# Gathering the rows of a graph stage by pair of edge tiles instead of by item, with places read from a table

### What is the reference?

```python
q = (feat @ Wq.T + bq).reshape(n, 8, 32)
k = (feat @ Wk.T + bk).reshape(n, 8, 32)
v = (feat @ Wv.T + bv).reshape(n, 8, 32)
score = einsum('ehd,ehd->eh', q[edge_dst], k[edge_src])
score = clip(score / sqrt(32), -10.0, 10.0)
ex = exp(score - segment_max(score, edge_dst)[edge_dst])
alpha = ex / segment_sum(ex, edge_dst)[edge_dst]
wv = segment_sum(alpha[:, :, None] * v[edge_src], edge_dst)
x = feat + wv @ Wp.T + bp
# then a feed-forward net, a mixture of 8 experts, three more
# graph attention layers, an MLP and a second mixture of experts
```

### Which lines change?

The gathers go by pair: 208 pairs of tiles are gathered, 416 indirect DMAs in place of 464, and a pair shared by several items stays in its place of the ring until its last item is weighed. So the place of an item is no longer its number modulo 12. The stage that prepares the items now also makes three small tables: the place of each item, the number of pairs that must have landed for it, and the last item of each pair. VectorE reads the place and the number ahead of the multiply and the place again ahead of the weighing, and addresses the ring by a register. SyncE waits for each pair's landing and passes it on in one semaphore, and passes on the freeing of places to GpSimd in another. The loads of the destination rows move from SyncE's queue to ScalarE's.

```diff
 GB = PAIRS // 2
+PLACES = 12
+AHEAD = 4
...
+        self.tables = sb("tables", [P, ITEMS + 8], I32)
+        self.item_tile = self.tables[0:1, :]
+        self.item_need = self.tables[32:33, 0:ITEMS]
+        self.item_place = self.tables[64:65, 0:ITEMS]
+        self.pair_done = self.tables[96:97, 0:PAIRS]
+        self.pair_src = sb("pair_src", [P, 2 * PAIRS], I32)
         self.src_of = sb("src_of", [P, SUBP], I32)
...
+        reached, turns = ph.sb("reached", [P, PAIRS]), ph.sb("turns", [P, ITEMS], I32)
...
+            nc.tensor.matmul(k.ps[4][:, 0:PAIRS], k.ones[0:TILES - 1, :], reached[0:TILES - 1, :], start=True, stop=True)
...
+            for s in range(2):
+                for b in range(2):
+                    nc.tensor.transpose(k.ps[2][:, (2 * s + b) * GB:(2 * s + b + 1) * GB], src[0:GB, b, s * P:(s + 1) * P], k.ident[0:GB, 0:GB])
...
+            c(v.tensor_scalar(reached[0:TILES - 1, :], iota_k[0:TILES - 1, 0:PAIRS], k.ps[0][0:TILES - 1, 0:1], None, ALU.is_ge))
...
+            c.mark(v.tensor_scalar(k.item_need[:], pair_of[32:33, :], 1.0, None, ALU.add))
+            c.mark(v.scalar_tensor_tensor(k.pair_done[:], iota_k[96:97, 0:PAIRS], 1.0, k.ps[4][96:97, 0:PAIRS], ALU.add, ALU.add))
+            c(v.tensor_scalar(turns[:], pair_of[:], float(-(-65536 // PLACES)), None, ALU.mult))
+            c(v.tensor_scalar(turns[:], turns[:], 16, None, ALU.arith_shift_right))
+            c(v.scalar_tensor_tensor(k.item_place[:], turns[64:65, :], float(-PLACES), pair_of[64:65, :], ALU.mult, ALU.add))
...
+            v.tensor_copy(k.pair_src[:].rearrange("p (b g s) -> p s b g", b=2, s=2),
+                          k.ps[2][:, 0:4 * GB].rearrange("p (s b g) -> p s b g", s=2, b=2))
...
-    RING = 12
+    RING = PLACES
     S = 4
     SH = 6
-    BATCHES = RING // 4
+    LEAD = 5
+    BATCHES = 3
     W = C + HEADS0
...
+        landed, freed = ph.sem("landed"), ph.sem("freed")
...
         @block.sync
         def _(sp):
-            def load(b, slot):
-                sp.dma_start(dst_row[:, slot, :], item_rows(k.dst_rows, 4 * b, 4)).then_inc(row_in[slot], 16)
-
-            for slot in range(BATCHES):
-                load(slot, slot)
-            turns, over = divmod(ITEMS // 4 - BATCHES, BATCHES)
-            with sp.Fori(0, turns) as i:
-                for slot in range(BATCHES):
-                    sp.wait_ge(hot_t_made, i * RING + (4 * slot + 4 + SH))
-                    load(i * BATCHES + (BATCHES + slot), slot)
-            for slot in range(over):
-                sp.wait_ge(hot_t_made, turns * RING + 4 * slot + 4 + SH)
-                load(turns * BATCHES + BATCHES + slot, slot)
+            for j in range(PAIRS):
+                sp.wait_ge(gathered[j % RING], (j // RING + 1) * 32)
+                sp.sem_inc(landed, 1)
+                i = j + AHEAD - RING
+                if 0 <= i < PAIRS - RING:
+                    done = sp.value_load(k.pair_done[0:1, i:i + 1], min_val=1, max_val=ITEMS)
+                    sp.wait_ge(weighted, done + S)
+                    sp.sem_inc(freed, 1)
 
         @block.gpsimd
         def _(pool):
 
-            for t in range(ITEMS):
-                r = t % RING
-                if t >= RING:
-                    pool.wait_ge(weighted, S + t - RING + 1)
+            for j in range(PAIRS):
+                r = j % RING
+                if j >= RING:
+                    pool.wait_ge(freed, j - RING + 1)
                 for s in range(2):
                     nc.gpsimd.indirect_dma_start(rows[:, r, s, :], None, k.kv_table,
-                                                 bass.IndirectOffsetOnAxis(ap=k.src_of[:, 2 * t + s:2 * t + s + 1], axis=0)
+                                                 bass.IndirectOffsetOnAxis(ap=k.pair_src[:, 2 * j + s:2 * j + s + 1], axis=0)
                                                  ).then_inc(gathered[r], 16)
-                if t == 1:
+                if j == 1:
                     nc.gpsimd.memset(k.acc[:, :, 0:W], 0.0).then_inc(cleared, 1)
 
         @block.scalar
@@ -753,6 +770,12 @@
             act.sem_inc(hot_t_made, SH)
             act.sem_inc(exped, S)
             act.sem_inc(hot_made, S)
+
+            def load(t, r, i):
+                if r % 4 == 0:
+                    if not isinstance(t, int) or t >= 4 * BATCHES:
+                        act.wait_ge(hot_t_made, t - 4 * BATCHES + 4 + SH)
+                    act.dma_start(dst_row[:, r // 4, :], item_rows(k.dst_rows, t, 4)).then_inc(row_in[r // 4], 16)
 
             def one_hot_t(t, r, i):
                 act.wait_ge(row_in[r // 4], (i + 1) * 16)
@@ -784,7 +807,7 @@
 
             act.wait_ge(consts, 2)
             act.activation(warm[:], one_col[:], ACT.Exp)
-            ringed(act, ITEMS, RING, [one_hot_t, None, None, None, None, None, exps_and_one_hot])
+            ringed(act, ITEMS, RING, [load] + [None] * (LEAD - 1) + [one_hot_t, None, None, None, None, None, exps_and_one_hot])
...
             def multiply(t, r, i):
-                dve.wait_ge(gathered[r], (i + 1) * 32)
+                at = dve.value_load(k.item_place[0:1, bass.ds(t, 1)], min_val=0, max_val=RING - 1)
+                need = dve.value_load(k.item_need[0:1, bass.ds(t, 1)], min_val=1, max_val=PAIRS)
+                dve.wait_ge(landed, need)
                 dve.wait_ge(q_made, ready(t, SH))
                 dve.wait_ge(reduced, t + S - 1)
-                v.tensor_tensor(prod[:, r % 2], psq[r % S][:, 0:2 * C].rearrange("p (s c) -> p s c", s=2), rows[:, r, :, 0:C], ALU.mult
-                                ).then_inc(multiplied, 1)
+                v.tensor_tensor(prod[:, r % 2], psq[r % S][:, 0:2 * C].rearrange("p (s c) -> p s c", s=2),
+                                rows[:, bass.ds(at, 1), :, 0:C].rearrange("p a s c -> p (a s) c"), ALU.mult).then_inc(multiplied, 1)
...
             def weigh(t, r, i):
+                at = dve.value_load(k.item_place[0:1, bass.ds(t, 1)], min_val=0, max_val=RING - 1)
                 dve.wait_ge(summed, free(t))
                 dve.wait_ge(exped, ready(t, S))
                 e = out_rows[:, r % S, :, C:W].rearrange("p s (h o) -> p s h o", o=1).to_broadcast([P, 2, HEADS0, HD0])
                 v.tensor_tensor(out_rows[:, r % S, :, 0:C].rearrange("p s (h d) -> p s h d", d=HD0),
-                                rows[:, r, :, C:2 * C].rearrange("p s (h d) -> p s h d", d=HD0), e, ALU.mult
+                                rows[:, bass.ds(at, 1), :, C:2 * C].rearrange("p a s (h d) -> p (a s) h d", d=HD0), e, ALU.mult
                                 ).then_inc(weighted, 1)
 
```

More of the change, by code:

```diff
@@ L172, in __init__ @@
         self.acc = sb("acc", [P, TILES, ACCW], F32)
-        self.item_tile = sb("item_tile", [1, ITEMS + 8], I32)
+        self.tables = sb("tables", [P, ITEMS + 8], I32)
[4 more added lines that the diff above has]
+        self.pair_src = sb("pair_src", [P, 2 * PAIRS], I32)
         self.src_of = sb("src_of", [P, SUBP], I32)
@@ L251, in _ @@
             v.memset(k.ones[:], 1.0)
-            v.memset(k.item_tile[:], 0)
+            v.memset(k.tables[:], 0)
             dve.wait_ge(base, 2)
```

### What did one profiled run look like?

The page is one execution under the profiler, slowest core; times in us unless marked ns, Lnnn a source line. Parts: engine busy times, 40 slices in busy tenths (PEclk is TensorE's granted clock), DMA queues, the critical chain, the costliest instruction groups (busy, mean ns, idle before and its releaser), DMA issues. The chain is left out here.

```text
span 4427.3 us, 74536 instructions
## 1 busy us (share of the span) xinstructions
PE 3523.6 (80%) x18686; PEld 2737.4 (62%) x18687; DVE 2869.7 (65%) x8633; ACT 2020.8 (46%) x6637; POOL 2022.6 (46%) x2092
## 2 busy tenths in 40 slices
PE   5788887895999567999868799976666677659995
PEld 3455555684888546777545678755544444448884
DVE  4688888546122358998766899876798776761112
ACT  0588887321222127888743689874321100212221
POOL 0577775000222115777720577773277777002221
PEclk9899999995999788999989899998788766859997
DMA  2577776344777757887752788775465433225556
GB/s 85 182 229 228 228 230 189 111 150 110 260 266 259 278 190 268 257 278 241 207 167 98 271 257 285 239 208 171 151 200 170 150 111 99 69 83 193 185 183 225
DMA packets 353514, 859.07 MB, mean 194 GB/s; under 512 B 52389, under 2 KB 162828, under 8 KB 344588
## 3 DMA queue, kind: packets, MB, share of 16 engines
q0 software_dynamic: 144384, 455.22, 33.4%
q1 hardware_dynamic: 208780, 399.80, 27.0%
HBM read 770.02 MB, written 84.81 MB: 193 GB/s over the span
## 5 line engine op out<-in xcount | busy, mean ns | idle before, releaser
L1868 POOL DMA_INDIRECT h<-h_table,src_of x944 | 906.4, 960 | 771.8 <-PE ps L1906 445.3
L1882 PE MATMUL ps<-h,gat_layer_hot 128*128 128x261 f32 (+1 forms) x3136 | 863.8, 421 | 198.7 <-DVE gat_layer_hot L2116 69.4
L1882 PEld LDWEIGHTS ps<-h,gat_layer_hot 128*128 128x128 f32 x3136 | 602.9, 204 | 378.1 <-issue 160.5
L1971 ACT ACTIVATE h<-h,gat_shared 128x128 f32<-128x128 f32 x1872 | 580.4, 389 | 61.8 <-DMA h<-h_table,src_of 61.5
L745 POOL DMA_INDIRECT edges_rows<-kv_table,src_of x464 | 459.0, 989 | 262.4 <-POOLq L211 121.6
L1868 POOL DMA_INDIRECT x<-h_table,src_of x448 | 429.4, 958 | 136.5 <-issue 129.8
L1032 ACT ACTIVATE acc<-ps,moe_experts_b 128x256 f32<-128x256 f32 (+1 forms) x512 | 201.3, 444 | 614.8 <-PE ps L982 614.8
L1882 PE MATMUL ps<-x,gat_layer_hot 128*128 128x261 f32 (+1 forms) x1504 | 409.7, 417 | 90.5 <-DVE gat_layer_hot L2116 41.3
L2146 DVE TENSOR_TENSOR acc<-acc,ps 128x522 f32 (+1 forms) x696 | 420.1, 604 | 91.2 <-issue 47.2
L982 PE MATMUL ps<-moe_experts_turned,moe_experts_w 128*128 128x256 f32 (+1 forms) x2048 | 404.8, 356 | 4.5 <-DMA moe_experts_w<-in_L_ffn_W 4.5
L993 PE MATMUL ps<-moe_experts_w,acc 128*128 128x256 f32 x1792 | 400.2, 381 | 3.2 <-DMA moe_experts_w<-in_L_ffn_W 3.0
(11 more groups left out here) (379 smaller groups left out, 5837.4 us busy)
## 6 DMA issues: line engine op xcount, KB each, us to landing
moe_experts_w<-in_L_ffn_W SPq DMA_DIRECT2D x128, 1024.0 KB, 5.7
gat_layer_hots<-hot_table SPq DMA_DIRECT2D x174, 562.0 KB
hot_table<-acc SPq DMA_DIRECT2D x58, 562.0 KB, 8.4
h<-h_table,src_of POOLq DMA_INDIRECT x944, 3.3
edges_dst_row<-dst_rows SPq DMA_DIRECT2D x58, 256.0 KB
acc<-src_rows SPq DMA_DIRECT2D x58, 256.0 KB, 6.1
acc<-dst_rows SPq DMA_DIRECT2D x58, 256.0 KB, 6.7
h_table<-h SPq DMA_DIRECT2D x10, 1280.0 KB
```

The costliest lines, as they stand in the source:

```text
L1868: nc.gpsimd.indirect_dma_start(g.rows(t, e, 0, W), None, g.table, bass.IndirectOffsetOnAxis(ap=k.src_of[:, 2 * t + e:2 * t + e + 1], axis= ...
L1882: mm = nc.tensor.matmul(k.ps[t % S * PIECES + p][:, 0:PIECE], hot[:, t % HOTS, e, :], g.rows(t, e, p * PIECE, (p + 1) * PIECE), start=(e = ...
L1971: last = act.mul(cols, cols, sums(t)[:, e, h:h + 1])
```

### How long did it take before?

| | |
|---|---|
| median of 3 runs | 4426.4 us (4424.79 to 4429.25) |
| the profiled execution | 4429.12 us, its span 4427.3 us |
| granted TensorE clock, mean | 0.895 |
| busy: PE, DVE, ACT, POOL | 80%, 65%, 46%, 46% |
| edge stage, 141 to 760 us: busy PE, DVE, ACT, POOL | 512.79, 522.49, 506.68, 464.63 us |
| the same: DMA share, granted clock | 0.73, 0.95 |

### What happened to the run time?

New time over old: 1.1111, so slower.

The changed kernel took 4916.8 us (median of 8 runs, 4909.36 to 4920.78) against 4425.9 us before, a ratio of 1.1111 with a 95% interval of 1.1099 to 1.1123. The direction was forecast, the size was not: 491 us where 212 us were.

A forecast was written before the change was run, and what follows sets the result against it. VectorE's queue was to bound the edge stage at 3.5 us an item, about 209 us more, plus some 3 us for preparing tables: 4426 + 209 + 3 = 4638 us, range 4560 to 4705 us.

The forecast's parts named there:

- That VectorE's queue would bind: First layer's edge stage: three more reads make VectorE's sequencer slowest, near 3.5 us an item, 812 us instead of 603.
- the size of one read: VectorE's program, per item: each of three added table reads holds the sequencer 0.65 us, from today's 304 ns load.
- the register work: VectorE's program, per item: the two computed places add 0.1 us to the sequencer's time.
- The tables: Ahead of the edge stage: preparing the tables adds some 3 us.
- The 63 us of gathers saved: GpSimd's queue in the edge stage: 48 fewer gathers at 1.305 us each, setting a floor near 543 us.
- That SyncE's relay and ScalarE's loads stay under the pace: Edge stage: SyncE's relay and ScalarE's loads stay under the new pace, with no time added for them.
- The other side: VectorE: reads overlap, items keep 2.22 us, GpSimd's 416 gathers set 543 us; about 4370 us; chance of faster 0.07.

### Why the prediction had the direction right and the size wrong

**The main cause.** In the changed kernel VectorE's sequencer, the part that works through the engine's queue, sets the pace of the stage. The change adds three table reads to VectorE's program for each item. Added alone to the kernel before, from the partitions where the change lays them, with their values unused, they took it from 4426.5 to 4861.4 us, 435 of the 491 us. Two parts stand in this. Three reads from the partition that was already read cost 206 us (4419.2 to 4625.3). And by their layout all four loads of an item became slow, some 524 ns instead of 304. The price of that shows in two kernels with three added reads that differ in the partition alone: from partition 64, with two slow loads an item, the time was 322.4 us above the kernel before on the same chip, from partition 32, with none, 219.8 us, so 103 us for two and, as an estimate, some 206 us for four. The 23 us that are left of the 435 go with more register operations in the queue, 8.2 an item instead of the 6.6 of the three reads from the old partition. The kernels with three added reads were run once each, against the kernel before on the same chip.

**That VectorE's queue would bind** was right. The forecast was that the reads can't be hidden, as the sequencer itself becomes the slowest, at 3.5 us an item in place of 2.61. With the three reads on the old partition and no computed places an item took 3.47 us. With one read added the time was the same (ratio 0.9996, 0.9986 to 1.0005): below the pace of the gathers the sequencer's work was free. In the changed kernel a round takes 4.6 us, which is the time from one multiply to the next. The Trainium skill, Perfetto Trace Analysis, section Sequencer Loop, says that the sequencer pushes an engine's instructions into a queue and starts executing control instructions itself. The trace agrees: before the change the sequencer's round took 1.6 us against 2.2 us of VectorE's steps, and it prepared the next multiply while this one's steps ran; with four reads the round is the longer of the two, and nothing is left to run ahead with.

**The step that failed is the size of one read.** The sum took 0.65 us for each of three reads and left the fourth, that of the add, as it was. That came from loads of 304 ns. In the changed kernel all four load in 518 to 525 ns (medians), and the two ahead of the multiply begin 1.0 us apart, at 602.2 and 603.2 us, where in the kernel with three reads on the old partition they begin 0.6 us apart, at 502.2 and 502.8 us. The row that was read was right for one layout only, and the new layout was in the diff. With both new tables on partition 0 the changed kernel took 4714.3 us instead of 4916.8, and the loads fell to 300 to 307 ns; so some 200 of the 279 us between the forecast of 4638 and the result are this step. The other 76 us would still have put the kernel 9 us above 4705 us, the upper bound of the forecast. The Trainium skill, DMA: Bandwidth & Descriptors, section Latency and other measured facts, gives a floor of about 600 ns for a `tensor_load`. Here a single load is shorter, 304 ns; with its register operations and its check a read on the old partition comes to 0.6 us, so the trace agrees if the whole read is meant, while the read across partitions took 1.0 us.

**The second term that was too small is the register work.** The sum had 0.1 us an item for the two computed places and came to 3.5 us. With both tables on partition 0 and all loads fast the changed kernel took 3.83 us an item: 0.33 us more, 76 us over 231 items. Its VectorE queue runs 9.6 register operations an item, against 6.6 in the kernel with three reads of the old table, which took 3.47 us. The changed kernel runs 10.0, against 8.2 where the same reads, laid alike, stood alone, and takes 4.69 us against 4.48. Both pairs come to about 0.11 us for each further register operation; that is an estimate, as none was tried alone, and in both pairs the rest of the change came with them. Of those that use the computed places, the two rows of the changed kernel's queue show 57 and 75 ns. Part of this miss is rounding: the terms as written, 1.5 + 3 x 0.65 + 0.1, are 3.55, and the round had been read as 1.6. The tables were put at 3 us; the first multiply starts 5.7 us later.

**The 63 us of gathers saved, with a floor near 543 us for the stage,** never came into play. In the changed kernel GpSimd waited 585.4 us for SyncE's word that a place is free. What the gathers are worth was shown without reads: 38 of 464 left out gave 4381.0 us, 38 us less (ratio 0.9908), so 1.0 us each. By that the 48 of the change would be worth about 48 us, an estimate, and not 63.

**That SyncE's relay and ScalarE's loads stay under the pace** was right: with these alone, still 464 gathers, the kernel took 4420.2 us, a ratio of 0.9997 (0.9987 to 1.0006).

**The other side**, that the reads overlap with one another and an item keeps its 2.22 us, didn't come: in the queue of the changed kernel the second read's load starts at 603.2 us, after the first one's check at 603.0.

### What carries over to other kernels?

Price an addition to an engine's program twice, in the engine's time and in its sequencer's time. Register reads don't show in busy time, but their rows under the engine's queue do: add them up for one round and compare with the pace of the loop; here one more read below the pace was free, and three that went above it cost 206 us. Count the register operations for addresses too. And take the price of an operation from a row with the same layout: here the same load was 304 or 524 ns by where the table ahead of it lay.

### What did the runs show that was not expected?

A table load on VectorE's queue took about 304 ns when the load ahead of it touched the same partition, or went between 0 and 32, and 515 to 530 ns when one of the two was on partition 64 and the other on 0 or 32. Four layouts agree, by the medians: all on 0 (300 to 307 ns), 32, 32, 32, 0 (302 to 305), 64, 64, 64, 0 (530, 311, 308, 530), and 64, 32, 64, 0 (518 to 524 with the reads alone, 518 to 525 in the changed kernel). Other partitions weren't tried, nor what in the hardware it is; TensorE's own reads from partition 0 kept their 302 ns in the changed kernel.

Busy time misleads on an engine held up by its queue. Windows of the changed kernel (us; busy of PE, PEld, DVE, ACT and POOL; granted clock; DMA share; GB/s):

```profile
300.00:400.00 100.00, 64.01 (x171) 41.23 (x170) 50.76 (x106) 47.38 (x126) 36.67 (x39) 0.74 0.40 114
```

No engine is busy for more than 64.01 us of this stretch although VectorE's queue is full. The same stretch before:

```profile
300.00:400.00 100.00, 84.60 (x311) 57.70 (x311) 87.66 (x196) 83.77 (x233) 76.25 (x79) 0.95 0.75 229
```

TensorE ran 311 matmuls in 84.60 us at a granted clock of 0.95; now it runs 171 in 64.01 us at 0.74. The granted clock is in parts of 2.4 GHz, so 0.74 means that part of the stretch ran at its lower level, 1.2 GHz. Some waiting doesn't bring it: with the three reads on the old partition TensorE ran 229 matmuls from 500 to 600 us, busy for 62.67 us, at 1.00, where the changed kernel ran 171 in 63.02 us at 0.76. The time from one multiply to the next equals the 4.6 us round of VectorE's queue in the rounds shown, so no cost of the lower clock is seen there; it wasn't tried apart.
